# A four-layer graph network on one core: one matmul instead of two for each tile in the scatter of three edge stages

## The diff under test

In the gated, plain and copied stages a tile gets one product. The one-hot matrix is only 128 columns wide: it is built from `rel` modulo 128. Which window an edge belongs to is a new table `part_of` (two columns of 0 or 1 for each edge), computed in `setup`. A new DVE instruction for each block, `pick`, multiplies the messages by the two columns of `part_of` into a doubled message of 2x64 columns, which becomes the moving operand. So the product gives both windows side by side. Besides:

- Messages are no longer padded in these stages, and `m_d` holds rows of 64 columns for them (128 KB a block instead of 256 KB).
- The gated stage gets a new order. PE: turn(n), project(n-1), multiply(n-3). ACT: copies(n), gates(n-2), hot(n-2), store(n-4). DVE: message n-3, match n-2 (one tensor_tensor for two tiles), pick n-3, one-hot rows of n+1, add n-4.
- In the plain stage the bias enters PSUM by a bfloat16 product of three split rows (`b1b3`), ACT copies the message out of PSUM, and the in-degree column and its adds are gone. The first attention message stage carries the column of ones instead (width `AW` = 70), and the node stage after it copies the in-degrees out.
- The attention message stages keep the old scheme as class `PairSums`; it first rebuilds the 0-to-255 index (`place`).
- In the copied stage only DVE waits for the gathered rows; POOL refills a buffer once it is `picked` and stored. The clearing of the pads is gone, and `acc` is cleared over 64 columns a group instead of 69.
- The rings of one-hot matrices are four deep (two in the gated stage).

```diff
-            for w in range(WIN):
-                mm = self.nc.tensor.matmul(self.parts[t // 2][:, t % 2, w, :], self.hots[k][:, t, w * P:(w + 1) * P], m[:, t, :],
-                                           start=True, stop=True)
+            mm = self.nc.tensor.matmul(part, self.hots[u % self.deep][:, t, :], self.split[u % 2][:, t, :, :],
+                                       start=True, stop=True)
...
+    def pick(self, dve, n, u, m):
+        tiles = slice(0, self.picked_first)
         need(dve, self.summed, BLK * (n - 1))
+        self.nc.vector.tensor_tensor(self.split[u % 2][:, tiles, :, :], wide(m[:, tiles, :], 2, WIN),
+                                     wide(self.S["part_of"][:, ds(n * BLK, self.picked_first), :], 3, self.width), ALU.mult).then_inc(self.picked, 1)
...
+            ins = self.nc.scalar.activation(hot[:, t, :], self.S["iota_n"][:, 0:P], ACT.Abs, scale=-1.0,
                                             bias=self.S["rel"][:, ds(n * BLK + t, 1)])
...
+        self.nc.vector.tensor_tensor(self.hots[u % self.deep][:, self.on_act:BLK, :], wide(self.S["iota_n"][:, 0:P], 1, count),
+                                     wide(self.S["rel"][:, ds(n * BLK + self.on_act, count)], 2, P), ALU.is_equal).then_inc(self.matched, 1)
...
 # setup
+                chain(nc.vector.tensor_scalar(part_of[:, :, 1], rel[:, :], float(P), None, ALU.is_ge))
+                chain(nc.vector.tensor_scalar(part_of[:, :, 0], rel[:, :], float(P), None, ALU.is_lt))
+                chain(nc.vector.scalar_tensor_tensor(out=rel[:, :], in0=part_of[:, :, 1], scalar=-float(P), in1=rel[:, :], op0=ALU.mult, op1=ALU.add))
...
+                for vec, rows in (("bfc", "bfc3"), ("b1b", "b1b3")):
+                    for i in range(3):
+                        chain(nc.vector.tensor_copy(cut_b[:, 0:C], S[vec][0:3, :]))
...
 # gated_edges, PE
                 def body(n, u, i):
                     turn(n, u, i)
-                    if has(n, 2):
-                        scatter(n - 2, u + UN - 2)
-                    project(n, u)
+                    if has(n, 1):
+                        project(n - 1, u + 1)
+                    if has(n, 3):
+                        sums.multiply(pe, n - 3, u + UN - 3)
...
 # gated_edges, DVE
+                def body(n, u, i):
+                    if has(n, 3):
+                        message(n - 3, u + 1)
+                        finish_message(n - 3, u + UN - 3, i + (u - 3) // RINGS)
+                    if has(n, 2):
+                        sums.match(dve, n - 2, u + UN - 2)
+                    if has(n, 3):
+                        pick(n - 3, u + UN - 3)
+                    if not (isinstance(n, int) and n + 1 >= NB):
+                        near.hot(dve, n + 1, u + 1, i)
+                    if has(n, 4):
+                        sums.add(dve, n - 4, u)
...
 # plain_edges, PE and ACT
+                    nc.tensor.matmul(to[:, :, :].rearrange("p t c -> p (t c)"), S["ones3"][:, :], S["b1b3"][:, :], start=True, stop=False, skip_group_check=True)
...
+                def take(n, u, r):
+                    act.wait_ge(mp_ready, n + 1)
+                    need(act, sums.picked, n - RINGS + 1)
+                    need(act, m_out[u % RINGS], 16 * r)
+                    nc.scalar.copy(m[u % RINGS][:, :, :], mp[u % 2][:, :, :]).then_inc(m_ready, 1)
...
 # copied_edges, POOL and DVE
-                        pool.wait_ge(sums.summed, BLK * (n - RINGS + 1))
+                        pool.wait_ge(sums.picked, n - RINGS + 1)
...
-                    ms = nc.vector.memset(z[k][:, :, C:MOVED], 0.0)
-                ms.then_inc(s_clear, 1)
-                nc.vector.memset(S["acc"][:, :], 0.0).then_inc(s_clear, 1)
-                dve.wait_ge(s_clear, 2)
+                nc.vector.memset(S["acc"][:, 0:(TILES + 1) * C], 0.0).then_inc(s_clear, 1)
```

More of the change, by code:

```diff
@@ new lines, in windows, with add @@
+    def windows(self, dve, n):
+        return self.nc.values_load_multi_w_load_instructions(self.S["lo_i"][0:1, ds(n * BLK, BLK)], engines=(dve.engine,),
+                                                             min_val=0, max_val=TILES - 1,
+                                                             skip_runtime_bounds_check_because="setup clamps the node of an edge to N - 1 ahead of taking its tile")[1]
+    def add(self, dve, n, u):
+        los = self.windows(dve, n)
+        for t in range(BLK):
+            if self.whole:
+                part = self.parts[u % 2][:, t, :, :]
+                if t == 0:
+                    dve.wait_ge(self.summed, BLK * (n + 1))
+            else:
+                part = self.parts[t // 2][:, t % 2, :, 0:self.width]
+                if t % 2 == 0:
+                    dve.wait_ge(self.summed, BLK * n + t + 2)
+            need(dve, self.added, BLK * n + t)
+            x = self.sums_to[:, ds(los[t], WIN), :]
+            self.nc.vector.tensor_tensor(x, x, part, ALU.add).then_inc(self.added, 1)
@@ L972, in add @@
             x = self.sums_to[:, ds(los[t], WIN), :]
-            ins = self.nc.vector.tensor_tensor(x, x, part[:, t % 2, :, 0:x.shape[2]], ALU.add)
-            if self.more is not None:
-                y = self.more[:, ds(los[t], WIN), :]
-                ins = self.nc.vector.tensor_tensor(y, y, part[:, t % 2, :, C:self.width], ALU.add)
-            ins.then_inc(self.added, 1)
+            self.nc.vector.tensor_tensor(x, x, part[:, t % 2, :, 0:self.width], ALU.add).then_inc(self.added, 1)
 class NearRows:
@@ new lines, in _ @@
+                with dve.Fori(0, (NB - LEAD) // UN - 2) as i:
+                    for u in range(LEAD + UN, LEAD + 2 * UN):
+                        body(i * UN + u, u, i)
+                for n in range(NB - UN, NB):
+                    body(n, n, 0)
+                for n in range(NB - 3, NB):
+                    if n + 1 < NB:
+                        sums.match(dve, n + 1, n + 1)
+                    message(n, n)
+                    finish_message(n, n, n // RINGS)
+                    pick(n, n)
+                    sums.add(dve, n - 1, n - 1)
@@ L1553, in _ @@
                 for n in range(NB - 2, NB):
-                    scatter(n, n)
+                    sums.multiply(pe, n, n)
                 pe.wait_ge(s_zero, 1)
@@ L1771, in body @@
                         x = sums_to[:, ds(b[k], WIN), :]
-                        ins = nc.vector.tensor_tensor(x, x, part[k][:, :, 0:x.shape[2]], ALU.add)
-                        if more is not None:
-                            y = more[:, ds(b[k], WIN), :]
-                            ins = nc.vector.tensor_tensor(y, y, part[k][:, :, C:width], ALU.add)
-                        ins.then_inc(added[k], 1)
+                        nc.vector.tensor_tensor(x, x, part[k][:, :, :], ALU.add).then_inc(added[k], 1)
                     dve.wait_ge(added[RING - 1], i + 1)
```

308 lines of the change are left out of this document (176 added, 132 removed).

## What the kernel has to compute

```python
x = x + L0(h)   # gated:  m = sigmoid(z@W_f+b_f) * softplus(z@W_s+b_s) * gate,  z = [h[dst], h[src], edge_attr]
x = x + L1(h)   # plain:  m = relu([h[src], h[dst], e] @ W1 + b1) @ W2 + b2
x = x + L2(h)   # two attention rounds, 5 heads, messages weighted by a softmax per node
x = x + L3(h)   # copied: m = h[src] * outdeg^-1/2;  then * indeg^-1/2, @ W + b, batch norm, elu
# in all of them: out = segment_sum(m, dst)
```

## The kernel as it stood

| | us |
|---|---|
| median of 3 runs (5560.16 to 5570.04) | 5562.25 |
| the profiled execution, own time | 5557.08 |
| its span (first to last instruction) | 5555.0 |
| busy: PE / DVE / ACT / POOL | 4095.7 / 3270.0 / 2967.9 / 3265.0 |
| mean granted TensorE clock | 0.871 |

### Profiler output for the unedited kernel

The page is one execution under the profiler, slowest core; times in us unless marked ns, Lnnn a source line. Parts: engine busy times, 40 slices in busy tenths (PEclk is TensorE's granted clock), DMA queues, the critical chain, the costliest instruction groups (busy, mean ns, idle before and its releaser), DMA issues. The chain is left out here.

```text
span 5555.0 us, 125887 instructions
## 1 busy us (share of the span) xinstructions
PE 4095.7 (74%) x31967; PEld 3075.3 (55%) x31967; DVE 3270.0 (59%) x7378; ACT 2967.9 (53%) x7228; POOL 3265.0 (59%) x3335
## 2 busy tenths in 40 slices
PE   1079996499961999975997679999299894155574
PEld 0068885487751666653773256666177552155552
DVE  3945557588876333337879943333688799622266
ACT  0268885466655555534872234555288324755547
POOL 0876662377732655525878965554188687677710
PEclk6589998799985999987999989999699997577785
DMA  9477774755547555541334455555133334622224
GB/s 256 87 168 179 179 180 101 155 155 154 152 121 204 123 120 120 120 98 53 121 106 95 95 132 120 120 121 122 33 121 121 90 92 96 142 78 79 79 65 145
DMA packets 1204167, 680.39 MB, mean 122 GB/s; under 512 B 625921, under 2 KB 1100477, under 8 KB 1202266
## 3 DMA queue, kind: packets, MB, share of 16 engines
q1 hardware_dynamic: 1039724, 532.72, 37.1%
q0 software_dynamic: 63360, 65.01, 7.0%
q10 hardware_dynamic: 100948, 81.22, 4.6%
HBM read 379.93 MB, written 298.10 MB: 122 GB/s over the span
## 5 line engine op out<-in xcount | busy, mean ns | idle before, releaser
L1989 DVE COPY zT_l<-zTp_l 128x512 f32<-128x512 f32 x196 | 135.5, 691 | 899.6 <-PE alp_l L1907 650.8
L933 ACT ACTIVATE hot_e<-iota_n,rel 128x256 f32<-128x256 f32 x980 | 422.8, 499 | 418.3 <-PE part_e L956 412.4
L973 DVE TENSOR_TENSOR acc<-acc,part_e 128x128 f32 x1176 | 335.2, 285 | 467.5 <-PE part_e L956 341.7
L1964 ACT ACTIVATE leak_l<-tp_l,bcat 128x512 f32<-128x512 f32 x588 | 375.9, 686 | 433.0 <-PE tp_l L1919 404.0
L956 PE MATMUL part_e<-z_e,hot_e 128*128 128x128 f32 x1568 | 282.4, 354 | 384.0 <-DVE acc L1687 187.0
L1059 POOL DMA_INDIRECT z_l<-h_d,src_i x392 | 384.1, 980 | 288.2 <-PE zTp_l L1100 192.1
L1059 POOL DMA_INDIRECT z_l<-g_d,src_i x392 | 384.6, 981 | 287.1 <-PE zTp_l L1100 190.9
L1969 ACT ACTIVATE leak_l<-tp_l,bcat 128x256 f32<-128x256 f32 x784 | 307.7, 476 | 345.1 <-PE tp_l L1926 345.1
L1059 POOL DMA_INDIRECT z_e<-h_d,src_i x392 | 377.9, 964 | 183.8 <-issue 96.8
L956 PEld LDWEIGHTS part_e<-z_e,hot_e 128*128 128x128 f32 x1568 | 260.2, 259 | 406.1 <-DVE acc L1687 187.2
L1195 POOL DMA_INDIRECT z_e<-h_d,row_of_e x392 | 384.7, 981 | 124.6 <-issue 113.1
(11 more groups left out here) (419 smaller groups left out, 11050.9 us busy)
## 6 DMA issues: line engine op xcount, KB each, us to landing
m_d<-m_e ACTq DMA_DIRECT2D x196, 256.0 KB, 2.2
m_d<-m_m SPq DMA_DIRECT2D x196, 256.0 KB
h_d<-h SPq DMA_DIRECT2D x56, 448.0 KB
relb_e<-rel_d SPq DMA_DIRECT2D x196, 128.0 KB
near_e<-h_d SPq DMA_DIRECT2D x392, 64.0 KB
near_e<-g_d SPq DMA_DIRECT2D x392, 64.0 KB
relb_l<-rel_d SPq DMA_DIRECT2D x196, 128.0 KB, 3.4
near_l<-h_d SPq DMA_DIRECT2D x392, 64.0 KB
```

Source lines behind the costliest of these rows:

```text
L933: ins = self.nc.scalar.activation(self.hots[k][:, t, :], self.S["iota_n"][:, :], ACT.Abs, scale=-1.0, bias=self.S["rel"][:, ds(n * BLK + t ...
L973: ins = self.nc.vector.tensor_tensor(x, x, part[:, t % 2, :, 0:x.shape[2]], ALU.add)
L1964: nc.scalar.activation(leak[u % 2][:, q, :], tp[q][:, :], ACT.Relu, bias=bcat[:, 0, q:q + 1], scale=1.0 - SLOPE).then_inc(leak_ready, 1)
```

## Timing with the edit

Run time went down by 1.1%.

The changed kernel takes 5500.42 us (median of 4 runs, 5498.35 to 5504.58), the kernel before in the same comparison 5561.66: ratio 0.9888, 95% interval 0.9871 to 0.9905. That is 61.2 us faster; 78.9 was forecast, 5483.4. The measured time lies inside the stated range of 5470 to 5525, but outside the favoured case (5470 to 5494, chance 0.62) and inside the span of rival 1 (5494 to 5535, chance 0.29). The profiled execution took 5498.78 us (span 5497.0), 58.3 less than that of before.

What follows compares the result with a forecast made beforehand. PE was taken to bound the gated stage, POOL the plain and copied ones. Gated -74.1, plain -3.6, copied -6.35, setup +3.25 and message stages +1.9 sum to -78.9 us: 5562.25 to 5483.4, range 5470 to 5525.

Steps and rivals of the forecast that it cites:

- the favoured case: Whole kernel: gated stage at 4.99 to 5.2 us a block, giving 5470 to 5494 us; chance 0.62.
- rival 1: Gated stage: ACT, PE and DVE hand-offs keep it above POOL's pace, at 5.4 us a block, 5513 us; chance 0.29.
- What bounds the kernel now: Plain and copied stages run at POOL's pace, 5.14 and 4.99 us a block; PE holds only the gated, 5.82.
- Gated, PE falls under the others: Gated stage: halved scatter takes 0.9 us off PE, leaving 4.7 a block, under POOL's 5.07.
- I take 5.0 to 5.05, just below POOL: Gated stage: ACT's time per block after the change, from 5.22 us before; POOL's is 5.07, the block forecast 5.10.
- By the row a pick costs POOL nothing: Pick's two SBUF inputs cost gathers zero, since 57 gathers beside a similar DVE tensor_tensor took 0.942 us.
- Rival 2: Gated, plain and copied stages: pick blocks gathers, costing 294 times the loss per pick, 5683 us at 0.68; chance 0.02.
- Copied stage: Zero gain per block; POOL's one stall at the start shortens, gaining 6.35 us (4 to 8).
- Setup: Splitting a second bias repeats 13 chained DVE instructions on the path: +3.25 us; dropped memsets start the first gather 1.1 earlier.
- Message stages: Both attention message stages: place, small POOL memsets and wider clears delay the first weighing, +1.1 and +0.8 us.
- Rival 3, the clock: Plain stage: PE's clock falls as its share drops to about 80%; half clock throughout costs +280 us; chance 0.02.
- the prediction's three signs of being wrong: Gated gathers over 1.3 us apart, a pick that lengthens a gather, or a plain stage that gets faster.

Runs made afterwards that it cites:

- e8: Changed kernel with the fourth tile's gather of each gated block left out, SP copying 128 fixed rows instead (messages not right): 5502.82 us, ratio 0.9893.
- e3: Changed kernel with hotT built by tensor_tensor (two SBUF inputs) instead of tensor_scalar in the gated, plain and logit stages: 5494.52 us, ratio 0.9875.
- e6: Changed kernel with the plain stage's pick reading the message from PSUM, not SBUF, and PE's second waiting for it: 5494.38 us, ratio 0.9879.
- e5: Changed kernel with three small PSUM adds on DVE ahead of the pick in the copied stage alone: 5531.13 us, ratio 0.9941.

## Review

### Why the prediction was off where it was

- **What bounds the kernel now: right.** The copied gathers stand 1.249 us apart behind the stall, where it was 1.248. Half of PE's scatter left there without effect, even with the clock at 0.50 instead of 0.77.
- **Gated, PE falls under the others: right.** PE is busy 92% at a granted clock of 1.00.
- **"I take 5.0 to 5.05, just below POOL": this is the step that failed.** ACT repeats after 5.285 us. I had measured one block in the earlier trace rows from its first copy to the end of its last issue and taken off 0.2. That length is as sized: 599.41 to 604.01 + 0.42 = 604.43 is 5.02. But the next copy starts at 604.52, so the repeat is 5.11, and the other three blocks of a turn take 5.62, 5.23 and 5.18. One block's timeline can't show that. Against the 5.10 of the sum it makes 98 x 0.185 = 18.1 us, nearly all of the 19 that the stage lacks. Rival 1 named this engine and had 0.29; its 5.4 was too high, but the measured time lies in its span. In the sum itself 5.2 us a block makes a gain of 64 us, not the 67 that stands there; nothing else hangs on it.
- **"By the row a pick costs POOL nothing": wrong, and it explains the plain stage.** The 57 gathers were all beside L1413, but had begun before it. In the earlier trace rows it starts 0.57 us after the gather of 601.12. None in 400 to 760 began while it ran, except one by 0.01 us. The case that costs was not among the rows. It was in the same trace, though, outside that window: three gathers, at 320.93, 332.46 and 361.68, began 0.17 to 0.27 us into L1413, with a tensor_scalar right behind it, and took 0.98, 1.07 and 1.08. One of them:

```profile
361.51 0.43 DVE L1413 TENSOR_TENSOR m_e<-ln_e,sg_e 128x256 f32<-128x256 f32 x1 [0.65 <-ACT sg_e L1363]
361.68 1.08 POOL L1059 DMA_INDIRECT z_e<-h_d,src_i  x1 [0.30 <-issue]
```

  The gather of 602.37 took 1.18. It began 0.19 us ahead of L1083, beside which the prediction put it, and during L944, the tensor_scalar that matches the one-hots. In the changed kernel:

```profile
614.33 0.68 DVE L959 TENSOR_TENSOR split_e<-m_e,part_of 128x512 f32<-128x512 f32 x1
614.35 1.57 POOL L1151 DMA_INDIRECT z_e<-h_d,src_i  x1 [0.30 <-issue]
614.93 0.88 DVE L1175 TENSOR_SCALAR hotT_e<-relb_e,iota_p 128x512 f32<-128x512 bf16 x2
```

  The gather starts 0.02 us behind the pick and lasts the pick's remaining 0.66 and 0.91 more. In 400 to 760, 68 gathers began during a pick. The six that did so within 0.024 us of its start took 0.94; the other 62 together took 18.4 us too long. There this only used POOL's slack; e8 and e3 show that the stage wouldn't be shorter without it. In the plain stage POOL waited for PE 4.0 us only, so it is paid: +7.5, of which e6 gave 6.4 back. Rival 2 had the mechanism, at a chance of 0.02. Its price per pick is 0.26 where it stands across a gather's start in the copied stage (e5), 0.07 in the plain stage (e6: 6.4 us over 98 blocks) and zero in the copied stage as built, where it begins at once after a landing. The Trainium skill, "SBUF — State Buffer", section "Who interferes with whom", which I had set aside for the row, is the better guide here: it says that two SBUF inputs contend with GpSimd's reads, one doesn't, and that whoever issues first keeps the port while the other blocks. The traces agree on the inputs (1.54 against 0.94 us with the pick's input in SBUF or PSUM) and on the gather that comes second. What they contradict is the exception that the Trainium skill infers there for making descriptors, on which I relied.
- **Copied stage: right.** -6.35 us forecast, -5.9 measured, with a stall of 6.91 us:

```profile
4783.37 1.29 DVE L959 TENSOR_TENSOR split_e<-z_e,part_of 128x512 f32<-128x512 f32 x2
4784.33 1.15 POOL L1764 DMA_INDIRECT z_e<-h_d,src_i  x1 [6.91 <-DVE split_e L959]
```

  POOL resumes 26.6 us after the first gather and did so 32.9 after it before.
- **Setup: about right, and hidden by luck.** The weights that the chain waits for landed at 119.4 us in the profile after and at 122.8 in that of before; over the 13 profiles of the changed kernel and its variants it is 119.2 to 124.7. So the starts alone don't decide it. But from that landing to the first gated gather it takes 173.1 to 173.2 us in all 13, and 170.2 before: +2.9, where +3.25 - 1.1 = +2.15 was forecast. The 3.4 us of the earlier landing are chance and hide this cost in the profiled pair.
- **Message stages: +1.9 forecast, none seen.** From the first logit gather to the first copied one it takes 3056.2 us before and 3056.0 after. Between the last plain gather and the first logit gather it is 3.0 us less, where -1.6 was forecast.
- **Rival 3, the clock:** the granted clock fell to 0.94 in the plain stage, where 1.00 was forecast. POOL, not PE, sets the pace there, and it cost nothing that the profile shows.

Of the prediction's three signs of being wrong two came: gated gathers over 1.3 apart (1.317) and a pick that lengthens a gather. The sum stayed as near as it did because its errors partly cancel: 19 and 7.5 us too hopeful in the gated and plain stages, against the earlier landing, the missing cost of the message stages and a shorter end of the plain stage.

Open: whether ACT's longer block is the loop's turn; and why POOL's pace with held-up gathers lies so near ACT's. I could argue that the lock lets POOL catch up until it meets the pick, but no run shows it.

### What to carry to other kernels

When a change removes the limit, size the next one over a whole turn of the loop (start of one instruction to its next start, averaged over the unrolling), with DMA issues as work; one block from first to last instruction leaves out the gaps between blocks. "It ran beside X and wasn't slower" is evidence only if the rows hold both orders of arrival. And if removing either of two suspects gives nothing, remove both before clearing them, and read the gain in the stage itself: here 4.2 of 12.5 us.

### What the runs showed of the hardware

- A gather on POOL (0.94 us) that begins while DVE runs a tensor_scalar, or a tensor_tensor with both inputs in SBUF, lasts the rest of that instruction and 0.82 us more (0.91 if hotT follows directly), if this is over 0.94. The longest took 1.57 in the changed kernel.
- If the gather began first, a tensor_tensor leaves it alone: 0.94 where it began only some 0.04 us ahead of the pick (17 gathers of the changed kernel's plain stage). A tensor_scalar doesn't quite: in e6's plain stage 10 gathers that began about 0.05 us ahead of hotT took a mean of 1.036.
- DVE instructions with an input in PSUM (the adds, the message's max and add, pick from `mp`) didn't lengthen it: 0.94 beside a running add in every stage.
- A pick that found a gather running was not lengthened (0.684 us in the gated stage, 0.692 in the plain one). hotT's tensor_scalar was: it takes 0.48 us, but the 30 in the plain stage of before (1100 to 1520) that started 0.4 to 0.6 us into a gather took a mean of 0.626.
